# A spare adjacency buffer of four query tiles, instead of two, for the first head of a batch

### What does this kernel compute?

```python
q = split_heads(x @ wq + bq)
k = split_heads(x @ wk + bk)
v = split_heads(x @ wv + bv)
scores = jnp.einsum('bhqd,bhkd->bhqk', q, k) * scaling
scores = scores + attn_bias[:, None, :, :]        # attn_bias is adj
attn = jax.nn.softmax(scores, axis=-1)
ctx = jnp.einsum('bhij,bhjd->bhid', attn, v)
ctx = ctx.transpose(0, 2, 1, 3).reshape(b, n, d)
x = _rmsnorm(x + ctx @ wo + bo, alpha1, gamma1)
x = _rmsnorm(x + jax.nn.silu(x @ w1 + b1) @ w2 + b2, alpha2, gamma2)
# and outside the layer: layernorm(x_in + x)
```

### Which lines change?

`adj_first` grows from two query tiles to four, so that the whole of head 0 reads it; `adj_s` is read from head 1 on. The spare is loaded in two DMAs of 512 KB instead of one, with a semaphore each, once all four tiles of head 0 have used it. Head 1 now waits for both halves of `adj_s`. The program's reserve for dynamic DMA descriptors is set to 1024 bytes, which makes room for the larger tile.

```diff
-        adj_first = sb("adj_first", [P, 2, N])
+        adj_first = sb("adj_first", [P, TT, N])
...
-        adj_first_loaded = sem("adj_first_loaded")
+        adj_first_loaded = [sem(f"adj_first_loaded{i}") for i in range(2)]
...
+            def load_adj_first(b):
+                for pair in range(2):
+                    load_adj(adj_first[:, 2 * pair:2 * pair + 2, :], b, pair, adj_first_loaded[pair])
...
-                        wait_apart(sp, logits_ready, score_no(b, 0, 1), zeroed)
-                        load_adj(adj_first[:, :, :], b + 1, 0, adj_first_loaded)
+                        wait_apart(sp, logits_ready, score_no(b, 0, TT - 1), zeroed)
+                        load_adj_first(b + 1)
...
-            load_adj(adj_first[:, :, :], 0, 0, adj_first_loaded)
+            load_adj_first(0)
...
-                    rows = adj_first[:, qt, :] if h == 0 and pair == 0 else adj_s[:, qt, :]
+                    rows = adj_first[:, qt, :] if h == 0 else adj_s[:, qt, :]
                     wait_apart(dve, scores_ready, score_no(b, h, qt), consts_loaded)
-                    if h == 0 and pair == 0:
-                        wait_apart(dve, adj_first_loaded, DMA * (b + 1), consts_loaded)
-                    elif h == 0 or h == 1 and pair == 0:
+                    if h == 0:
+                        wait_apart(dve, adj_first_loaded[pair], DMA * (b + 1), consts_loaded)
+                    elif h == 1:
                         wait_apart(dve, adj_loaded[pair], DMA * (b + 1), consts_loaded)
...
-    nc = _bacc.Bacc("TRN2", target_bir_lowering=False, num_devices=1)
+    nc = _bacc.Bacc("TRN2", target_bir_lowering=False, num_devices=1, dynamic_dma_scratch_size=1024)
```

### Where does the old version spend its time?

The page is one execution under the profiler, slowest core; times in us unless marked ns, Lnnn a source line. Parts: engine busy times, 40 slices in busy tenths (PEclk is TensorE's granted clock), DMA queues, the critical chain, the costliest instruction groups (busy, mean ns, idle before and its releaser), DMA issues. The chain is left out here.

```text
span 2011.0 us, 37267 instructions
## 1 busy us (share of the span) xinstructions
PE 1950.1 (97%) x10336; PEld 1695.2 (84%) x10336; DVE 1454.2 (72%) x3022; ACT 1231.2 (61%) x2408; POOL 1007.0 (50%) x1005
## 2 busy tenths in 40 slices
PE   7999999999999999999986999999999999999998
PEld 5788888888888888888875899999999999999997
DVE  6898888988998889988985555555655555655644
ACT  4888788877888788877874344344433343444432
POOL 3444444443444434444444566555565666555643
PEclk9999999999999999999997999999999999999999
DMA  7444554445444554445424222222211122222011
GB/s 211 122 131 127 147 151 122 114 133 164 122 131 124 143 161 114 126 126 161 130 73 153 88 74 74 78 78 78 78 47 44 70 74 78 78 78 78 16 40 40
DMA packets 114581, 210.12 MB, mean 104 GB/s; under 512 B 18160, under 2 KB 46576, under 8 KB 114544
## 3 DMA queue, kind: packets, MB, share of 16 engines
q1 hardware_dynamic: 114544, 209.67, 35.6%
HBM read 96.35 MB, written 37.75 MB: 67 GB/s over the span
## 5 line engine op out<-in xcount | busy, mean ns | idle before, releaser
L379 POOL TENSOR_SCALAR probs<-probs,inv_sum 128x512 f32<-128x512 f32 x256 | 402.1, 1571 | 504.0 <-DVE inv_sum L552 502.4
L447 ACT ACTIVATE probs<-probs,neg_max 128x512 f32<-128x512 f32 x512 | 364.6, 715 | 75.3 <-DVE neg_max L546 74.8
L538 DVE CUSTOM_DVE_ANT_0 probs<-ps_s,adj_s 128x512 f32<-128x512 f32 x480 | 309.4, 681 | 40.3 <-DMA adj_s<-in_adj 37.2
L564 DVE TENSOR_TENSOR pT_lo<-ps_t,pT_hi 128x1024 fp32r<-128x1024 f32 x256 | 312.0, 1219 | 28.2 <-ACT pT_hi L455 27.5
L455 ACT ACTIVATE pT_hi<-ps_t 128x1024 fp32r<-128x1024 f32 x256 | 261.3, 1021 | 85.3 <-PE ps_t L688 83.3
L1156 DVE TENSOR_TENSOR h_lo<-hidden,h_hi 128x512 fp32r<-128x512 f32 x192 | 166.6, 868 | 175.4 <-ACT h_hi L1062 174.9
L688 PEld LDWEIGHTS ps_t<-ident,probs 128*128 128x128 f32 x2048 | 239.4, 140 | 36.2 <-DVE probs L558 2.4
L688 PE MATMUL ps_t<-ident,probs 128*128 128x128 f32 x2048 | 265.9, 273 | 1.5 <-DVE probs L558 1.5
L1271 PE MATMUL ps_y<-w_hi,h_hi 128*128 128x384 f32 x768 | 257.9, 336 | 0.0
L1271 PE MATMUL ps_y<-w_hi,h_lo 128*128 128x384 f32 x768 | 256.6, 334 | 0.0
L1271 PE MATMUL ps_y<-w_lo,h_hi 128*128 128x384 f32 x768 | 256.6, 334 | 0.0
(11 more groups left out here) (104 smaller groups left out, 4131.4 us busy)
## 6 DMA issues: line engine op xcount, KB each, us to landing
q_both<-stage_q SPq DMA_DIRECT2D x192, 192.0 KB, 3.7
ctx_dram<-ctx_stage SPq DMA_DIRECT2D x256, 96.0 KB, 2.0
k_hl<-stage_k SPq DMA_DIRECT2D x192, 96.0 KB, 2.4
adj_s<-in_adj SPq DMA_DIRECT2D x32, 512.0 KB, 3.7
xT_raw<-in_xT SPq DMA_DIRECT2D x16, 768.0 KB, 4.7
ctx_a<-ctx_dram SPq DMA_DIRECT2D x16, 768.0 KB, 4.6
ctx_b<-ctx_dram SPq DMA_DIRECT2D x16, 768.0 KB, 6.1
x<-in_x SPq DMA_DIRECT2D x16, 768.0 KB, 5.8
```

Source lines behind the costliest of these rows:

```text
L379: pool.tensor_scalar(probs[:, at, :], probs[:, at, :], inv_sum[:, at:at + 1], None, ALU.mult).then_inc(probs_ready[1], 1)
L447: nc.scalar.activation(probs[:, at, :], probs[:, at, :], ACT.Exp, bias=neg_max[:, at:at + 1], accum_out=row_sum[:, at:at + 1])\
L538: nc.vector.tensor_tensor_reduce(out=probs[:, at, :], in0=ps_s[qt % 2][:, :], in1=rows, scale=1.0, scalar=-BIG, op0=ALU.add, op1=ALU.max, ...
L564: nc.vector.tensor_tensor(pT_lo[:, h % 2, s, :, :].rearrange("p q k i -> p (q k i)"), ps_t[pair][:, :, :].rearrange("p q n -> p (q n)"), p ...
```

### How long did it take before?

| | |
|---|---|
| median of 3 runs | 2014.05 us (2013.85 to 2014.87) |
| profiled execution, time and span | 2012.8 us, 2011.0 us |
| busy share of the span | TensorE 97%, VectorE 72%, ScalarE 61%, GpSimd 50% |
| granted TensorE clock, mean | 0.991 |
| L538 over `adj_s`, 128x512, x480 | 309.4 us, 681 ns each; 40.3 us idle before it |
| loads of `adj_s`, x32 | 512 KB each, 3.7 us from issue to landing (median) |
| DMA share in the first 40th of the span | 7 tenths, 211 GB/s; then mostly 4 to 5 tenths up to the middle |

### What did the forecast say?

TensorE was taken to set the attention half's pace, VectorE close behind. 15 x (1.05 + 0.30), about 20 us saved, against 2 to 3 us of start-up, made 17 us less: 1997 us, 8 in 10 between 1989 and 2004.

### Did it help?

New time over old: 0.988, so faster.

| | before | after |
|---|---|---|
| median | 2014.46 us of 4 runs (2013.85 to 2017.69) | 1991.33 us of 4 runs (1988.46 to 1992.25) |
| ratio, 95% interval | | 0.988, 0.9862 to 0.9897 |
| profiled span | 2011.0 us | 1989.4 us |
| last row maximum of the attention phase | 1044.5 us | 1023.4 us |

The kernel is 1.2% faster: 23.1 us by the medians, 21.6 us by the two profiled spans. The attention phase ends 21.1 us earlier, so the feed-forward phase behind it (966.5 us before, 966.0 us after) has no part in it. The prediction had 1997 us, from 1989 to 2004.

What follows compares the result with a forecast made beforehand.

Steps and rivals of the forecast that it cites:

- Only part of VectorE's wait counts: Batch boundaries, attention half: of VectorE's 37.2 us over 14 waits, TensorE loses only part, about 20 us in all.
- the standstill: TensorE between a batch's last projection matmul and the transposes: 1.05 us lost at one boundary, counted 15 times.
- a late k projection: After the boundary VectorE is still late with the k projection; TensorE's step is 0.30 us too long, 15 times.
- an average wait of 0.75 us in 15: TensorE's recorded waits for the row maximum, set a little above the 0.63 us at the boundary read.
- The start-up: 512 KB more loaded at the start, 3.7 us by the page, counted as 2 to 3 us against the gain.
- the step that failed in the mechanism: At each batch boundary, head 0's second pair waits for a load issued only once head 7 finished with the buffer.
- A delay of the projection copies or of the token load: Further 512 KB per batch gives TensorE 1.7 us per batch, start-up pays 3.7 us: about 2023 us; chance of slower 0.03.
- The other rival: VectorE's mid-batch backlog could swallow the 0.30 us gained at the k projection; no chance of its own given.

### Why was the prediction right, and where it was off?

**Main cause: shown.** The kernel is 23.1 us faster because VectorE no longer waits at 15 batch boundaries for the second half of the adjacency, and TensorE, which sets the pace of the attention phase, no longer stands still behind it: 1.38 us less per boundary, 20.7 us in all. With the new buffer loaded but not read for the second pair of query tiles, the ratio to the kernel before was 1.0008; with the old buffer and the load merely issued earlier, the kernel took 1990.82 us, against 1990.44 us for the change on the same chip.

**Only part of VectorE's wait counts: right.** The prediction took 37.2 us of VectorE's wait for about 20 us of TensorE's time, since TensorE has a projection to do while VectorE waits. The forecast of 1.05 us for the standstill and 0.30 us for a late k projection came out as read at the boundary from which it was taken: the transposes follow the last projection matmul after 1.15 us instead of 2.20 us, and v's projection after 0.23 us instead of 0.53 us. It left out 0.11 us in the first step of v's projection (0.28 us, now 0.17 us), so this boundary is worth 1.46 us and not 1.35.

That one boundary could stand for all 15 was luck in part. In the kernel before, the step from the last projection matmul to the transposes takes 1.49 to 2.94 us at the 15 boundaries, so another one would have given 0.34 to 1.79 us for the standstill, and a sum of 10 to 31 us. The mean of that step is 2.14 us, close to the 2.20 us that was read, and together the boundaries gave 20.7 us where 20.3 was forecast. The prediction set its boundary beside an average wait of 0.75 us in 15; three of those waits (3.2 us) lie near the end of the phase, have nothing to do with the load, and are still there after the change.

With the load of the second half issued still later, behind the copies of k as well, TensorE stood still 5.11 us longer at a boundary where VectorE waited 5.10 us longer. The part of the wait that TensorE covers was 1.94 us of 2.73 us and then 1.93 us of 7.83 us: a fixed stretch of work and not a share.

**The start-up: the mis-sized term.** The prediction charged 2 to 3 us for 512 KB more at the start, because the DMA engines are busiest there. It cost nothing that shows: q's first copies were issued at 16.15 us instead of 16.28 us, the second batch's token load at 41.86 us instead of 42.16 us, and TensorE came to the first boundary 0.4 us earlier. A high DMA share was taken for a queue on the path. This term is about 3 of the 6 us between 1997 and 1991.33 us, and the boundaries 0.4 us; the rest is within the interval of the ratio, 0.9862 to 0.9897, or 20.7 to 27.8 us.

**Why the load was late: the step that failed in the mechanism.** The prediction said that the load is issued only once head 7 has finished with the buffer. The condition was in the program, but another one bound: the buffer was free at 533.8 us, and SyncE issued the load at 538.7 us, after eight copies of q that took it 6.1 us to issue and two stores of a context that took 0.85 us. With the load put between the fourth and the fifth of those copies, and nothing else changed, VectorE's wait fell from 37.2 us in 14 to 3.4 us in 8 and the kernel took 1990.97 us, and 1990.82 us beside the change on one chip (1990.44 us). The larger buffer works because it makes the late load harmless, as only head 1 needs it then. For the sum this made no difference; for the choice of a remedy it does, since moving one load needs no memory and no further 8.4 MB of reads (210.12 MB moved before, 218.51 MB after). What the spare has in its favour is room: after the move the load landed only 0.3 us before VectorE came to it at one boundary, and at 8 others VectorE still waited for it, up to 0.8 us, which TensorE covered.

The Trainium skill, page "DMA: Bandwidth & Descriptors", section "Issuing engines are not separate DMA queues", says that issuing from several engines saves only the issuing time, "which is usually small relative to the DMA itself". For one copy the trace agrees: 0.77 us to issue, 3.4 us (median of these eight) from issue to landing. For the queue as a whole it does not: the eight kept SyncE issuing for 6.1 us, longer than the 3.7 us in which the load behind them lands.

**The rivals: neither occurred.** A delay of the projection copies or of the token load by the further 512 KB per batch was priced at 1.7 us per batch. With the larger buffer loaded in full but not read for the second pair, the ratio to the kernel before was 1.0008 (0.9995 to 1.002), so the traffic costs at most 0.2%, 4 us in all. The other rival, that VectorE's backlog in mid-batch would swallow the 0.30 us, did not occur either: after the change the step into v's projection is 0.23 us at all 15 boundaries.

### What carries over to other kernels?

When an engine waits for a load, look at when its buffer became free and at what the issuing queue did between that moment and the issue, before buying a buffer: a queue that waits and issues in program order can be the cause. Price such a wait on the engine that sets the pace, from its last instruction before the gap to the first after it, at every repeat of the gap and not at one, and do not charge DMA traffic unless some wait in the trace ends on it.

### What did the runs show of the hardware?

A standstill of TensorE can cost more than its length. In the kernel with the load issued later, TensorE stood for 5.9 us at a boundary; after that the granted clock was 0.50 (1.2 GHz), 512-column matmuls followed each other at about 0.43 us (600.04 to 600.47) instead of 0.23 us, and the clock was back at 1.00 (2.4 GHz) in the window from 605 us. That was 2.6 us more at this boundary, about a third of the 7.3 us that the later load cost there. The granted clock was 0.50 after the standstill at all 15 boundaries of that kernel (5.2 to 6.7 us long). In the kernel before, after 0.79 us of standstill and after its longest, 1.54 us (477.86 to 479.40), the granted clock stayed at 1.00. The Trainium skill, page "TensorE: Matmul & The Clock Gate", section "Part 1: The HAM clock gate", says that the idle array falls back to half rate, 1.2 GHz. The trace agrees: 0.50 after 5.9 us of standstill.

SyncE's time to issue did not follow the bytes: 0.41 us for a 512 KB load, and 6.12 us for eight copies of q of 192 KB or less, 0.77 us each. Four such copies took 2.44 us ahead of the second load and 4.12 us behind it where the load was issued earlier; why was not tried.

The kernel before gave 2008.74, 2014.46 and 2015.31 us in three sets of runs, the kernels without the wait 1990.44 to 1991.33 us in four; so the gain of 23.1 us depends on the set, and was 24.9 us for the same change in another. It varies within one trace as well: from one boundary to the next the kernel before takes 63.6 to 65.1 us, the changed one 62.90 us each time. What made the kernel with the wait vary was not tried.
